# A decoder's class experts: f32 products replaced by products of rounded high parts and rests

### What is the reference?

```python
probs = softmax(x @ Wg + bg)                   # x: layernormed tokens, 256 classes
idx = argmax(probs); p = probs[idx]
e_idx = idx % 8
h = relu(einsum('bsd,edf->besf', x, We) + be)  # We: 8 x 256 x 256
out = einsum('besf,bse->bsf', h, onehot(e_idx)) * p
x = x + out
```

### Which lines change?

The class weights get a rounded copy (high part) and a rest, the original less the copy. ScalarE makes the four casts at the start of the second cross-attention, GpSimd the four subtractions after its first two powers there. The transposed tokens get the same split in each cycle of the experts: ScalarE rounds them with a second copy out of PSUM, and VectorE subtracts at the head of its cycle. Each pair's two f32 products become six products of the rounded type: high by high, high by rest, rest by high, for both chunks. Some tensors move to other addresses to make room; TensorE waits for the token split before it overwrites the PSUM bank that both read.

```diff
+        f1_we_lo = carver(c0_rounded_weights, C0_SPLIT + KC * KEYS)(128, KC, E1 * D)
+        tr = carver(c0_rounded, C0_ROUNDED)
+        f1_we_hi, f1_xT_hi, f1_xT_lo = tr(128, KC, E1 * D), [tr(128, KC, L) for _ in two], [tr(128, KC, L) for _ in two]
...
# GpSimd, second cross-attention
-                with gp.Fori(0, HALF) as n:
+                for s in two:
+                    deviation(s, 0)
+                for pair in range(E1 // 2):
+                    cols = slice(pair * 2 * D, (pair + 1) * 2 * D)
+                    gp.wait_ge(f1_we_cast, pair + 1)
+                    gp.tensor_tensor(f1_we_lo[:, :, cols], f1_we[:, :, cols], f1_we_hi[:, :, cols].bitcast(F32), ALU.subtract)\
+                        .then_inc(f1_we_split, 1)
+                with gp.Fori(1, HALF) as n:
                     for s in two:
-                        gp.wait_ge(*ready("c1_stats", s, n))
-                        gp.tensor_tensor(c1_rs, c1_mv[:, 1:2], power[0:L, 0:1], ALU.pow).then_inc(sems["c1_rstd"][s], 1)
+                        deviation(s, n)
...
# VectorE, experts
+                def split(coming):
+                    s, n = coming
+                    v.wait_ge(*ready("f1_xT_hi", s, n))
+                    v.tensor_tensor(f1_xT_lo[s].rearrange("p c k -> p (c k)"), bank[4][:, 0:KC * L],
+                                    f1_xT_hi[s].rearrange("p c k -> p (c k)").bitcast(F32), ALU.subtract)\
+                        .then_inc(sems["f1_xT_split"][s], 1)
...
                 def cycle(now, done, coming, later):
+                    if coming:
+                        split(coming)
                     if later:
                         stats(later)
...
# ScalarE, second cross-attention
+                act.wait_ge(loaded["l1"], 16 * L1_LOADS)
+                for pair in range(E1 // 2):
+                    cols = slice(pair * 2 * D, (pair + 1) * 2 * D)
+                    act.copy(f1_we_hi[:, :, cols], f1_we[:, :, cols]).then_inc(f1_we_cast, 1)
                 pipelined_cycles(act, cross1_cycle)
...
# ScalarE, experts, tokens(later)
+                    act.wait_ge(*freed("f1_h_psum", s, n))
+                    act.copy(f1_xT_hi[s].rearrange("p c k -> p (c k)"), bank[4][:, 0:KC * L])\
+                        .then_inc(sems["f1_xT_hi"][s], 1)
...
# TensorE, experts, hidden(now, pair)
-                    for c in range(KC):
-                        ins = pe.matmul(bank[pair][0:L, :], f1_xnT[s][:, c, :],
-                                        f1_we[:, c, pair * 2 * D:(pair + 1) * 2 * D], start=c == 0, stop=c == KC - 1)
+                    parts = [(x, w, c) for c in range(KC) for x, w in
+                             ((f1_xT_hi[s], f1_we_hi), (f1_xT_hi[s], f1_we_lo), (f1_xT_lo[s], f1_we_hi))]
+                    for i, (x, w, c) in enumerate(parts):
+                        ins = pe.matmul(bank[pair][0:L, :], x[:, c, :], w[:, c, pair * 2 * D:(pair + 1) * 2 * D],
+                                        start=i == 0, stop=i == len(parts) - 1)
...
                     if later:
+                        pe.wait_ge(*ready("f1_xT_split", *coming))
                         tokens(later)
...
                 tokens((0, 0))
+                pe.wait_ge(f1_we_split, E1 // 2)
                 pipelined_cycles(pe, cycle)
```

More of the change, by code:

```diff
@@ L181, in decoder @@
         w1 = carver(weights, WEIGHTS)
-        a1_qkv, a1_proj, a1_bproj, a1_bqkv = w1(128, KC, 3 * D), w1(128, H // GR, D), w1(L, D), w1(L, 3 * D)
+        a1_qkv, a1_bproj, a1_bqkv = w1(128, KC, 3 * D), w1(L, D), w1(L, 3 * D)
+        w1(128, C0_SPLIT_AT - KC * 3 * D - 4 * D)
+        f1_we = w1(128, KC, E1 * D)
+        a1_proj = w1(128, H // GR, D)
         c1_q, c1_kv, c1_o = w1(128, KC, D), w1(128, KC, 2 * D), w1(128, KC, D)
@@ L186, in decoder @@
         f1_wg, f1_bg = w1(128, KC, D), w1(L, D)
-        f1_we, f1_be = w1(128, KC, E1 * D), w1(E1, D)
+        f1_be = w1(E1, D)
         t = carver(arena, ARENA)
@@ L267, in decoder @@
         t = carver(arena, ARENA)
+        t(128, C0_ROUNDED)
         c1_ctx = [t(CTR, CT, D) for _ in two]
@@ L465, in decoder @@
         signal("f1_logit_psum", 1, in_order=True)
+        signal("f1_xT_hi", 1, in_order=True)
+        signal("f1_xT_split", 1, in_order=True)
+        f1_we_cast, f1_we_split = sem("f1_we_cast"), sem("f1_we_split")
         signal("f1_route", 7, credit=True, in_order=True)
@@ L472, in decoder @@
         signal("f1_bias_ready", 1, credit=True, in_order=True)
-        signal("f1_h_psum", E1 // 2, in_order=True)
+        signal("f1_h_psum", E1 // 2, credit=True, in_order=True)
         signal("f1_chosen", E1 + 1, credit=True, in_order=True)
@@ L792, in cross1, with deviation @@
                     gp.memset(padded, 0.0).then_inc(pads_zeroed, 1)
-                with gp.Fori(0, HALF) as n:
+                def deviation(s, n):
+                    gp.wait_ge(*ready("c1_stats", s, n))
+                    gp.tensor_tensor(c1_rs, c1_mv[:, 1:2], power[0:L, 0:1], ALU.pow).then_inc(sems["c1_rstd"][s], 1)
+                for s in two:
[6 more added lines that the diff above has]
+                with gp.Fori(1, HALF) as n:
                     for s in two:
-                        gp.wait_ge(*ready("c1_stats", s, n))
-                        gp.tensor_tensor(c1_rs, c1_mv[:, 1:2], power[0:L, 0:1], ALU.pow).then_inc(sems["c1_rstd"][s], 1)
+                        deviation(s, n)
             def experts():
@@ L2074, in cycle @@
                         s, n = now
+                        pe.wait_ge(*ready("f1_xT_split", s, n))
                         pe.wait_ge(*ready("f1_route", s, n))
```

### What did one profiled run look like?

How to read it: one execution, slowest core, us unless ns; L and a number is a source line. 1 busy time by engine, 2 the same in 40 slices (tenths; PEclk the granted TensorE clock), 3 DMA queues, 4 the chain that set the end, 5 groups by cost and what they waited for, 6 DMA issues and landing times.

```text
span 2348.3 us, 45129 instructions
## 1 busy us (share of the span) xinstructions
PE 2099.9 (89%) x14792; PEld 1470.4 (63%) x14792; DVE 1344.8 (57%) x4394; ACT 1229.3 (52%) x4284; POOL 786.7 (34%) x715
## 2 busy tenths in 40 slices
PE   5886599999999999999994999996887899999798
PEld 3554467777777777777763888884555555555343
DVE  3665556666666666666654000004886666666676
ACT  4775365555555555555641222113676688888211
POOL 2332755555555555555521122223333000000000
PEclk9998799999999999999997999997999999999899
DMA  9920000000000000000002777652000100000000
GB/s 215 191 38 15 8 8 9 9 12 13 12 13 12 11 7 12 12 12 12 5 5 99 216 215 217 189 145 41 1 0 1 34 21 20 15 18 1 6 12 14
DMA packets 94012, 111.30 MB, mean 47 GB/s; under 512 B 10301, under 2 KB 86690, under 8 KB 93602
## 3 DMA queue, kind: packets, MB, share of 16 engines
q1 hardware_dynamic: 86274, 100.11, 16.0%
q0 software_dynamic: 7584, 9.21, 2.2%
HBM read 94.83 MB, written 31.12 MB: 54 GB/s over the span
## 4 chain that ended last, share of the span: by engine, by line
PE 66%; issue 19%; DVE 7%; ACT 5%; POOL 1%; DMA 1%; SPq 0%; DVEq 0%; POOLq 0%; ACTq 0%
PE bank L1762 18%; PE bank L1628 10%; PE bank L1922 6%; PE bank L1935 6%; PE bank L1788 5%; PE bank L1879 5%; PE bank L2067 5%; ACT arena L1420 4%; PE bank L1718 3%; PE bank L1774 2%; DVE arena L854 2%; PE bank L1815 1%; PE bank L1641 1%; PE bank L2089 1%; ACT arena L1446 1%
## 5 line engine op out<-in xcount | busy, mean ns | idle before, releaser
L1628 PE MATMUL bank<-ident,arena 112*122 112x112 f32 (+6 forms) x2884 | 380.8, 268 | 160.0 <-ACT arena L1446 33.4
L1628 PEld LDWEIGHTS bank<-ident,arena 112*122 112x122 f32 (+6 forms) x2884 | 314.7, 140 | 262.6 <-issue 124.6
L1479 ACT ACTIVATE arena<-arena 112x488 f32<-112x488 f32 x256 | 180.5, 705 | 370.5 <-DVE arena L1127 370.4
L717 POOL TENSOR_TENSOR arena<-arena,power 122x8 f32<-122x8 f32 (+1 forms) x160 | 262.5, 1641 | 113.4 <-DVE arena L1152 111.2
L1762 PE MATMUL bank<-c_rounded 128*122 128x512 f32 x768 | 291.3, 409 | 7.3 <-DVE X L1173 7.3
L1570 ACT ACTIVATE arena<-bank,arena 125x112 f32<-125x112 f32 x768 | 262.2, 373 | 60.3 <-DVE arena L1280 57.5
L1127 DVE CUSTOM_DVE_ANT_0 arena<-bank,arena 112x488 f32<-112x488 f32 x256 | 170.1, 665 | 160.4 <-PE bank L1788 150.8
L1159 DVE COPY arena<-bank 122x448 f32<-122x448 f32 x256 | 160.3, 626 | 147.2 <-PE bank L1628 145.1
L1420 ACT ACTIVATE arena<-arena 112x112 f32<-112x112 f32 x512 | 192.5, 381 | 78.8 <-DVE arena L854 78.8
L664 POOL TENSOR_TENSOR arena<-arena 112x448 f32<-112x448 f32 x128 | 120.4, 941 | 258.8 <-DVE arena L862 258.8
L1762 PEld LDWEIGHTS bank<-c_rounded 128*122 128x122 f32 x768 | 141.5, 184 | 79.6 <-issue 16.8
(11 more groups left out here) (220 smaller groups left out, 4110.7 us busy)
## 6 DMA issues: line engine op xcount, KB each, us to landing
arena<-in_L_ffn_w SPq DMA_DIRECT2D x42, 1024.0 KB, 5.3
sorted_rows<-const_blank_rows SPq DMA_DIRECT2D x1, 16254.0 KB, 96.8
arena<-in_ctx SPq DMA_DIRECT2D x32, 375.0 KB
arena<-sorted_rows SPq DMA_DIRECT2D x21, 258.0 KB, 4.6
weights<-in_L_xattn_Wkv SPq DMA_DIRECT2D x1, 2048.0 KB, 14.0
weights<-in_L_ffn_We SPq DMA_DIRECT2D x2, 1024.0 KB
X<-in_x SPq DMA_DIRECT2D x1, 1792.0 KB, 9.8
token_sums<-X SPq DMA_DIRECT2D x1, 1792.0 KB, 10.5
```

Of the source, the lines that this page charges most:

```text
L717: gp.tensor_tensor(c0_unit_rs[i][0:rows, :], c0_ms[i][0:rows, :], power[0:rows, 0:8], ALU.pow)\
L1479: act.activation(c0_P[h % 2], c0_P[h % 2], ACT.Exp, bias=c0_neg[s][:, h:h + 1], scale=-1.0, accum_out=c0_sum[s][:, h:h + 1]).then_inc(sems ...
L1628: return pe.transpose(dst, src, ident[0:rows, 0:rows])
```

### How long did it take before?

| | |
|---|---|
| median of 3 runs | 2352.75 us (2352.70 to 2352.86) |
| the profiled execution | 2350.12 us, span 2348.3 us, mean granted clock 0.968 |
| second cross-attention, 1910 to 2184 us | TensorE 256.79 us busy, VectorE 180.75, ScalarE 225.60, GpSimd 6.57 |
| experts, 2194 to 2343 us | TensorE 140.69 us busy, VectorE 112.04, ScalarE 23.43, GpSimd 7.11 |
| granted clock, 2184 to 2194 us / 2194 to 2343 us | 0.52 / 1.00 |

### Faster or slower?

About level: a run takes 0.39% less time than it did.

The changed kernel takes 2340.78 us (median of 6 runs, 2339.58 to 2346.06) against 2352.01 us: a ratio of 0.9961 with a 95% interval of 0.9947 to 0.9975. Timed a second time it takes 2341.19 us against 2348.36 us, 0.9969 (0.9957 to 0.9982). The gain is 7 to 11 us, against the 12.5 us that were forecast. The two traces show that it is what is left of a larger gain and a large loss. The boundaries are the first memset of the second cross-attention (GpSimd) and the first statistics of the experts (VectorE); both differences to the last row are worked out from the rows' start times.

The account below looks back on a forecast made before the run. TensorE was taken to bound the experts' cycle before, VectorE after: 0.9 us less over about 16 cycles, 14 us, less about 1 us for the start and 0.5 us for splitting, nets 12.5 us; 2340.2 us, range 2334 to 2346.

Parts of the forecast that it names:

- TensorE's products: Experts stage: six rounded products per pair take 1.40 us, four pairs about 5.6 us; TensorE gives up about 1.3 us a cycle.
- The cycle of the experts: TensorE sets the 9.6 us cycle; afterwards VectorE, with 8.5 us of work, bounds it at about 8.7 us, 0.9 us less.
- The start of the experts: Longer start of the experts stage from one more copy and the subtraction: a loss of about 1 us.
- The split of the weights: Second cross-attention: idle time hides most of ScalarE's four casts, GpSimd waits between small operations; 0.5 us charged for both.
- The way to a slower end: Experts: VectorE's subtraction waits for ScalarE's second copy, delays choices over 1 us a cycle; time near 2358 us; slower 0.03.
- The sum: Whole kernel: 14 us gained over about 16 cycles, less about 1 us and 0.5 us, nets about 12.5 us.

### Why the number was right and the sum behind it was not

**TensorE's products: right.** It was forecast that the six rounded products of a pair take 1.40 us, as in the first cross-attention, and that TensorE gives up 1.3 us a cycle. Twelve take 2.79 us in the trace after.

**The cycle of the experts: the size nearly right, the mechanism wrong.** It was forecast that TensorE sets the cycle before the change and that VectorE then "becomes the bound": its own work, 8.5 us with the new subtraction, would set a cycle of 8.7 us. The cycle measures 8.45 us, 1.13 us less than before. With VectorE's subtraction left out it stayed at 8.46 us, so VectorE's work is not the bound; nor is TensorE's alone, which stood still for 0.66 to 0.73 us in every cycle until the route came. What sets the cycle is a routing loop: VectorE's route between its choices, up to the one-hot that marks each token's expert, then on TensorE the one-hot's transpose, the first pair, the bias and the coming batch's logits, then the next route. Before the change the route also had to wait, between the choices, for the products of pairs 1 to 3, so that the loop ran through nearly all of TensorE's work (TensorE stood still for 0.52 to 0.59 us in a cycle) and the forecast's starting point was nearly right. In that loop the change removed VectorE's waits for pairs 1 to 3 (0.82 us in one cycle of the trace before) and shortened TensorE's part from 3.72 to 3.38 us; together 1.1 us. With the coming batch's logits multiplied ahead of the one-hot's transpose, so out of the loop, the cycle fell to 8.28 us with all work kept (one trace); a limit of TensorE's follows there. The experts gained 16.0 us of stage time where 13 us (14 less a start of 1 us) were forecast.

**The start of the experts: the size right, the reason not.** One microsecond was charged for one more copy and the subtraction. The transpose of the first one-hot comes 8.43 us after the stage's first statistics (8.33 before), so these two cost 0.1 us there; the first choice comes after 12.90 us (12.85 before). The second batch's first choice comes 10.56 us after the first batch's (9.56 before), and there lies the microsecond: the granted clock was 0.50 until 2210 us, into that second stretch, where before the change it was 1.00 throughout. At 0.50 the coming batch's logits took 2.05 us instead of 1.12, and VectorE waited 1.09 us for them.

**The split of the weights: wrong, and by far the largest miss.** "I charge 0.5 us for both" rested on idle time: ScalarE idled 7.61 us before its first copy, and GpSimd waited between small operations. The casts fitted; they were left in place when most of the loss was won back. GpSimd's subtractions did not collide with its own work either, but with VectorE's: one normalization from SBUF to SBUF, 0.41 us long, was shut out for 8.45 us until all four subtractions were done; TensorE stood for 8.20 us and came back at a granted clock of 0.53. The stage grew by 11.0 us, from 363.34 to 374.30 us. With the same subtractions placed about 12 us earlier, after VectorE's first normalization, the stage took 363.90 us and the kernel 2330.62 us, 10.6 us less than the changed kernel on the same chip. So 10.4 of the 11.0 us are shown to be the shut-out; the other 0.6 us stay open.

The Trainium skill, "SBUF — State Buffer", section "Who interferes with whom", bears on this: a VectorE instruction in a mode that uses both of its port pairs contends with GpSimd, and "Whoever issues first gets the shared pair for the whole instruction; the other **fully blocks** (not throttle)." The trace agrees on the kind: the normalization from SBUF was blocked, the sums with one input in PSUM were not. Which ports the normalization used no run here shows. On the length the measurement goes further: the block lasted not one subtraction of 2.34 us but through the rest of four in a row.

**The way to a slower end: did not come.** It was feared that the subtraction at the head of VectorE's cycle holds back the choices by over 1 us. It takes 0.39 us, and with it left out the cycle was 8.46 us, as with it.

**The sum.** The main cause of the outcome is the routing loop shortened by the faster class products, 16.0 us in the experts; 11.0 us of that were lost in the stage before, 10.4 of them to the shut-out. The traces thus account for 5.0 us, less than half of the 12.5 us that were forecast; the medians differ by 11.2 us in the first timing and 7.2 us in the second. What lies above 5.0 us is not explained by the changed stages: the untouched part ahead of them ends up to 6.3 us apart between executions. That the predicted 2340.2 us lay 0.6 us from the median is luck: two misses that partly cancel, and scatter.

### What carries over to other kernels?

Before idle time of GpSimd is filled with long work on SBUF, look at what VectorE does in that stretch, not only at what GpSimd does: here a normalization from SBUF to SBUF waited 8.45 us until the work was over, instructions that read PSUM did not, and moving the work by about 12 us won 10.6 us, more than the change had won over the kernel before on that chip (7.2 us). Where two engines hand each other work in every cycle, follow the loop from one engine to the other and back before naming the busier engine as the bound, above all where each of them is seen to wait for the other; an edit that takes work off an engine and leaves the cycle as it was is the cheapest test of that.

### What did the runs show of the hardware?

- VectorE's normalization stayed blocked across the borders of GpSimd's instructions: it was issued 0.94 us into the first of four and ended 0.15 us after the fourth, 8.45 us in all. In the row of four, with no idle time listed between them, there was no point at which it got in. All eight traces with the subtractions at this place show it, at 8.44 or 8.45 us.
- Less work for TensorE made the cycle longer. With two rounded products a pair instead of six the granted clock over 100 us of the experts fell from 1.00 to 0.64, the cycle rose from 8.45 to 8.99 us, and the part from the experts' first statistics on took 151.2 us instead of 150.1; the coming batch's logits took 2.05 us instead of 1.12. What TensorE did in this stretch was to stand still for 1.98 to 2.73 us in each cycle. The Trainium skill, "TensorE: Matmul & The Clock Gate", section "What's actually happening", calls the throttled clock the default that activity releases; the trace agrees, 0.64 being a mixture of the two levels.
